# Attention: the maximum's three parts on 96 rows, moved by two transfers a half, and the denominators' reciprocal and spreading later in the round

### What is the reference?

```python
# x: (8, 512, 128).  Three layers, D = 128, 16 heads of 8:
x = x + 0.5 * ffn(layernorm(x), ...)      # holds an attention and a routed MLP of 8 experts
x = x + attn(layernorm(x), W_q, W_k, W_v, W_o)
x = x + 0.5 * ffn(layernorm(x), ...)      # the same weights

# the attention in each of the three (with rope in the second, biases in the others)
scores = einsum('blhd,bshd->bhls', q, k) / sqrt(8)
weights = softmax(scores, axis=-1)        # over 512 keys, less the row's maximum
out = einsum('bhls,bshd->blhd', weights, v).reshape(B, L, 128) @ W_o.T
```

### Which lines change?

The 32 columns of maxima of a half are first repeated by GpSimd to 96, so that the transposition puts them on 96 partitions, three times over. Each third then becomes another of the three parts; a small table of factors (`part_marks`), loaded with the weights, tells the partitions apart. The three parts of one member then lie on 48 neighbouring partitions, and one transfer moves them into three rows of `q_stack`: two transfers a half. GpSimd's splitting has a multiplication by that table in the middle. The table's load is one more of the weights' loads, and GpSimd waits for the projection's stores ahead of its first splitting. Apart from that, VectorE's reciprocal of the denominators goes from unit 4 of a round to unit 12, and in SyncE's program the spreading comes behind the loading of the first half of the next stack instead of ahead of it.

```diff
--- before.py
+++ after.py
...
@@ -190,6 +191,7 @@
         (k.gate_w[:, 0:EXPERTS], a["gate_w"]), (k.gate_w[:, EXPERTS:], a["coef_w"]),
         (k.res[:], a["mlp"][EXPERTS]), (k.gate_b[:], a["gate_b"]), (k.rank[:], a["rank"]),
         (k.up_to[:], a["up_to"]), (k.row_marks[:], a["row_marks"]), (k.slot_marks[:], a["slot_marks"]),
+        (k.part_marks[:], a["part_marks"]),
     ]
     for dst, src in loads:
         sp.dma_start(dst, src).then_inc(loaded, 16)
@@ -681,6 +683,7 @@
     KT = TPB
     MAXES = HEADS * TPB
     HM = MAXES // 2
+    MR = PARTS * HM
     HQ = SEQ // 2
     LAG = 24
     PV_LAG = 3
@@ -715,14 +718,16 @@
         o_den = sb("o_den", [P, SEQ])
         den = sb("den", [P, SEQ // DH])
         maxes = k.maxes
-        m_row = sb("m_row", [HM, P])
-        m_rest = sb("m_rest", [HM, P])
-        m_part = sb("m_part", [HM, 2, PARTS, P], BF16)
+        m_thrice = sb("m_thrice", [P, MR])
+        m_row = sb("m_row", [MR, P])
+        m_rest = sb("m_rest", [MR, P])
+        m_high = sb("m_high", [MR, 2, P], BF16)
+        m_part = sb("m_part", [MR, 2, P], BF16)
         *loaded, v_loaded = loads
         o_zeroed = sem("o_zeroed")
         q_scored, q_maxed = map(sem, ("q_scored", "q_maxed"))
-        m_turned, m_moved, m_first, m_less, m_second, m_split = map(sem, (
-            "m_turned", "m_moved", "m_first", "m_less", "m_second", "m_split"))
+        m_repeated, m_turned, m_moved, m_less, m_second, m_split = map(sem, (
+            "m_repeated", "m_turned", "m_moved", "m_less", "m_second", "m_split"))
         m_loaded = [sem("m_loaded0"), sem("m_loaded1")]
         k_scored, exp_done, pv_done, o_moved = map(sem, ("k_scored", "exp_done", "pv_done", "o_moved"))
         o_stored, n_loaded, d_loaded, d_inverted, d_stored, d_spread, o_free = map(sem, (
@@ -746,12 +751,10 @@
         def load_max(sp, b, half):
 
             sp.wait_ge(m_split, 2 * b + half + 1)
-            for i in range(PARTS):
-                for m in range(2):
-                    at = m * ROW_TILE + MAX_ROW + i
-                    sp.dma_start(k.q_stack[b % 2][at:at + 1, half * PAIRS // 2:(half + 1) * PAIRS // 2, :],
-                                 m_part[m * HM // 2:(m + 1) * HM // 2, half, i, :]
-                                 ).then_inc(m_loaded[half], 16)
+            for m in range(2):
+                at = m * ROW_TILE + MAX_ROW
+                sp.dma_start(k.q_stack[b % 2][at:at + PARTS, half * PAIRS // 2:(half + 1) * PAIRS // 2, :],
+                             m_part[m * MR // 2:(m + 1) * MR // 2, half, :]).then_inc(m_loaded[half], 16)
 
         o_rows = k.o_dram.rearrange("(g c) (j t) -> j g c t", g=4, j=GROUPS)[:, :, 0:VW, :]
@@ -796,14 +799,14 @@
                     if r >= 2:
                         sp.wait_ge(pv_done, BLOCKS // 2 * (r - 1))
                     load_v(k, sp, r, r % 2, v_loaded)
-                if r >= 2:
-                    spread(sp, r - 1)
                 if r < BATCH - 1:
                     if r >= 1:
                         sp.wait_ge(k_scored, UNITS * (r - 1) + UNITS // 2)
                     else:
                         sp.wait_ge(loaded[0], 16 * STACK_LOADS)
                     load_stack(sp, r + 1, 0)
+                if r >= 2:
+                    spread(sp, r - 1)
                 if r < BATCH:
                     load_max(sp, r, 0)
                 if r < BATCH - 1:
@@ -851,21 +854,20 @@
 
             def turn_maxes(b, half):
 
-                pe.wait_ge(q_maxed, UNITS * b + UNITS // 2 * (half + 1))
+                pe.wait_ge(m_repeated, 2 * b + half + 1)
                 moved = GROUPS * (b - 1) + 2 if half == 0 else GROUPS * b
                 if moved > 0:
                     pe.wait_ge(o_moved, moved)
-                pe.transpose(ps_o[0:HM, 1, 0:P], maxes[:, half * HM:(half + 1) * HM],
-                             k.ident[:]).then_inc(m_turned, 1)
+                pe.transpose(ps_o[0:MR, 1, 0:P], m_thrice[:], k.ident[:]).then_inc(m_turned, 1)
 
             def score_keys(b, v):
 
                 j, kt, two = v // 8, v % 8 // 2, v % 2
                 pair = 2 * j + two
                 if v == 0:
-                    pe.wait_ge(m_loaded[0], 16 * 2 * PARTS * (b + 1))
+                    pe.wait_ge(m_loaded[0], 16 * 2 * (b + 1))
                 if v == UNITS // 2:
-                    pe.wait_ge(m_loaded[1], 16 * 2 * PARTS * (b + 1))
+                    pe.wait_ge(m_loaded[1], 16 * 2 * (b + 1))
                 await_ring("keys", b * UNITS + v)
                 out = ring_slot("keys", b * UNITS + v)
                 for m in range(2):
@@ -941,7 +943,7 @@
                         dve.wait_ge(q_scored, UNITS * r + w + 1)
                         dve.tensor_reduce(by_pair[:, half, :, c], ring_slot("queries", r * UNITS + w), AX.X,
                                           ALU.max).then_inc(q_maxed, 1)
-                    if r >= 2 and w == 4:
+                    if r >= 2 and w == 12:
                         dve.wait_ge(d_loaded, 16 * GROUPS * (r - 1))
                         dve.reciprocal(den[:], den[:]).then_inc(d_inverted, 1)
@@ -974,11 +976,9 @@
                 act.wait_ge(m_turned, idx + 1)
                 if idx >= 1:
                     act.wait_ge(m_split, idx)
-                act.mul(m_row[:], ps_o[0:HM, 1, 0:P], -1.0).then_inc(m_first, 1)
-                if b >= 1:
-                    act.wait_ge(m_loaded[half], 16 * 2 * PARTS * b)
-                act.wait_ge(m_first, idx + 1)
-                act.mul(m_part[:, half, 0, :], ps_o[0:HM, 1, 0:P], -1.0).then_inc(m_moved, 1)
+                act.mul(m_row[:], ps_o[0:MR, 1, 0:P], -1.0)
+                act.activation(m_high[:, 0], ps_o[0:MR, 1, 0:P], ACT.Identity,
+                               scale=k.part_marks[0:MR, 0:1]).then_inc(m_moved, 1)
 
             for r in range(BATCH + 1):
                 for w, two in units_of(r):
@@ -1005,14 +1005,19 @@
             def split(b, half):
 
                 idx = 2 * b + half
+                pool.wait_ge(q_maxed, UNITS * b + UNITS // 2 * (half + 1))
+                pool.tensor_copy(m_thrice[:].rearrange("p (m i c) -> p m i c", m=2, i=PARTS),
+                                 maxes[:, half * HM:(half + 1) * HM].rearrange("p (m c) -> p m c", m=2).unsqueeze(
+                                     2).to_broadcast([P, 2, PARTS, HM // 2])).then_inc(m_repeated, 1)
                 pool.wait_ge(m_moved, idx + 1)
-                pool.tensor_tensor(m_rest[:], m_row[:], m_part[:, half, 0, :],
-                                   ALU.subtract).then_inc(m_less, 1)
-                pool.tensor_tensor(m_part[:, half, 1, :], m_row[:], m_part[:, half, 0, :],
-                                   ALU.subtract).then_inc(m_second, 1)
+                pool.tensor_tensor(m_rest[:], m_row[:], m_high[:, 0], ALU.subtract).then_inc(m_less, 1)
                 pool.wait_ge(m_less, idx + 1)
+                pool.tensor_scalar(m_high[:, 1], m_rest[:], k.part_marks[0:MR, 1:2], None,
+                                   ALU.mult).then_inc(m_second, 1)
                 pool.wait_ge(m_second, idx + 1)
-                pool.tensor_tensor(m_part[:, half, 2, :], m_rest[:], m_part[:, half, 1, :],
+                if b >= 1:
+                    pool.wait_ge(m_loaded[half], 16 * 2 * b)
+                pool.tensor_tensor(m_part[:, half], m_rest[:], m_high[:, 1],
                                    ALU.subtract).then_inc(m_split, 1)
 
             def divide(b):
@@ -1027,6 +1032,8 @@
                                    ALU.add).then_inc(biased, 1)
                 pool.wait_ge(biased, 1)
             pool.sem_inc(o_free, 1)
+            for sem_, value in stores:
+                pool.wait_ge(sem_, value)
             for r in range(BATCH + 1):
                 if r >= 1:
                     split(r - 1, 1)
@@ -1541,7 +1548,9 @@
     import numpy as np
 
     f = np.float32
+    part = np.arange(P)[:, None] % (PARTS * PAIRS * TPB // 2) // (PAIRS * TPB // 2)
     return {
+        "part_marks": (part > np.arange(2)).astype(f) * np.array([-1, 1], f),
         "ones": np.stack([np.triu(np.ones((P, P), f), 1), np.ones((P, P), f)], 1),
         "rank": np.tile(np.arange(EXPERTS, 0, -1, dtype=f), (P, 1)),
         "up_to": np.tile(np.tril(np.ones((EXPERTS, EXPERTS), f)), (P, 1, 1)),
```

More of the change, by code:

```diff
@@ L91, in __init__ @@
         self.marks = sb("marks", [P, 2, P])
+        self.part_marks = sb("part_marks", [P, 2])
         self.before_ones = sb("before_ones", [P, P], BF16)
@@ L159, in _ @@
             dve.wait_ge(zeroed, 2)
-WEIGHT_LOADS = 15
+WEIGHT_LOADS = 16
 def by_member(ap):
```

### Where does the old version spend its time?

How to read it: one execution, slowest core, us unless ns; L and a number is a source line. 1 busy time by engine, 2 the same in 40 slices (tenths; PEclk the granted TensorE clock), 3 DMA queues, 4 the chain that set the end, 5 groups by cost and what they waited for, 6 DMA issues and landing times. The chain is left out here.

```text
span 1925.4 us, 31795 instructions
## 1 busy us (share of the span) xinstructions
PE 1470.6 (76%) x11904; PEld 617.3 (32%) x11904; DVE 1320.9 (69%) x1900; ACT 1116.2 (58%) x1538; POOL 418.4 (22%) x473
## 2 busy tenths in 40 slices
PE   2478888888588948388888887347888888858894
PEld 2212222222557944112222222221222222255794
DVE  6898888883572237888888882789888888356222
ACT  6347777778233424267777776534777777823342
POOL 3500000000165535300000000250000000016554
PEclk9868998989589978688899899577899988958997
DMA  7512222211012732412122211051222221001275
GB/s 203 200 65 59 62 62 62 61 46 22 16 54 92 219 114 79 159 50 60 60 60 61 59 42 33 7 201 62 61 62 60 62 60 46 21 18 52 90 214 166
DMA packets 105995, 153.20 MB, mean 80 GB/s; under 512 B 27099, under 2 KB 75115, under 8 KB 104994
## 3 DMA queue, kind: packets, MB, share of 16 engines
q1 hardware_dynamic: 100866, 142.91, 24.7%
q0 software_dynamic: 4992, 8.45, 1.3%
HBM read 99.78 MB, written 52.15 MB: 79 GB/s over the span
## 5 line engine op out<-in xcount | busy, mean ns | idle before, releaser
L942 DVE TENSOR_REDUCE maxes<-f_att_ring 128x2 f32<-128x1024 f32 x512 | 606.8, 1220 | 85.7 <-PE f_att_ring L848 76.8
L990 ACT ACTIVATE f_att_probs<-f_att_ring 128x1024 f32<-128x1024 f32 x512 | 515.9, 1027 | 177.7 <-PE f_att_ring L873 170.5
L894 PE MATMUL f_att_ps_o<-f_att_probs,v 128*9 128x256 f32 x4096 | 334.9, 401 | 3.5 <-ACT f_att_probs L990 3.4
L942 DVE TENSOR_REDUCE maxes<-a_att_ring 128x2 f32<-128x1024 f32 x256 | 303.6, 1220 | 44.9 <-PE a_att_ring L848 40.3
L990 ACT ACTIVATE a_att_probs<-a_att_ring 128x1024 f32<-128x1024 f32 x256 | 258.1, 1026 | 90.5 <-PE a_att_ring L873 86.8
L873 PE MATMUL f_att_ring<-q_stack,k_stack 51*128 51x512 bf16 x1024 | 211.9, 410 | 78.8 <-DMA q_stack<-f_att_m_part 55.7
L848 PE MATMUL f_att_ring<-k_stack,q_stack 48*128 48x512 bf16 x1024 | 219.6, 426 | 65.4 <-PEq L1487 28.6
L894 PE MATMUL a_att_ps_o<-a_att_probs,v 128*9 128x256 f32 x2048 | 168.1, 403 | 1.6 <-ACT a_att_probs L990 1.6
L873 PEld LDWEIGHTS f_att_ring<-q_stack,k_stack 51*128 51x128 bf16 x1024 | 49.7, 94 | 311.0 <-DVE maxes L942 134.3
L1297 ACT ACTIVATE f_moe_hidden<-f_moe_psh,f_moe_weights 128x256 f32<-128x256 f32 x184 | 76.8, 470 | 122.0 <-PE f_moe_psh L1244 118.7
L873 PE MATMUL a_att_ring<-q_stack,k_stack 51*128 51x512 bf16 x512 | 105.9, 410 | 41.3 <-DMA q_stack<-a_att_m_part 31.0
(11 more groups left out here) (180 smaller groups left out, 1696.0 us busy)
## 6 DMA issues: line engine op xcount, KB each, us to landing
f_moe_weights<-in_mlp SPq DMA_DIRECT2D x46, 578.0 KB, 4.4
q_stack<-q_dram SPq DMA_DIRECT2D x96, 96.0 KB
k_stack<-k_dram SPq DMA_DIRECT2D x96, 96.0 KB
v<-v_dram SPq DMA_DIRECT2D x24, 288.0 KB, 3.0
q_dram<-f_proj_part SPq DMA_DIRECT2D x16, 384.0 KB, 2.8
k_dram<-f_proj_part SPq DMA_DIRECT2D x16, 384.0 KB, 2.6
q_stack<-q_dram SPq DMA_DIRECT2D x96, 64.0 KB
k_stack<-k_dram SPq DMA_DIRECT2D x96, 64.0 KB
```

Source lines behind the costliest of these rows:

```text
L894: last = pe.matmul(ps_o[32 * g:32 * g + VW, j % 2, q], v_sb[b % 2][:, kt, 4 * j + g, :], probs[:, (8 * j + 2 * kt + g // 2) % PROBS, g % 2 ...
L942: dve.tensor_reduce(by_pair[:, half, :, c], ring_slot("queries", r * UNITS + w), AX.X, ALU.max).then_inc(q_maxed, 1)
L990: act.activation(probs[:, v % PROBS], ring_slot("keys", b * UNITS + v), ACT.Exp, scale=SCALE).then_inc(exp_done, 1)
```

### What were the times without the change?

| what | value |
|---|---|
| time, median of 3 runs | 1931.08 us (1926.67 to 1932.68) |
| the profiled execution | 1927.6 us, span 1925.4 us |
| TensorE matmul busy | 1470.6 us (76%) |
| VectorE busy | 1320.9 us (69%) |
| ScalarE busy | 1116.2 us (58%) |
| GpSimd busy | 418.4 us (22%) |
| row maxima, line 942, x512 and x256 | 1220 ns each |
| exponentials, line 990, x512 and x256 | 1027 and 1026 ns each |

### What happened to the run time?

Slower: a run takes 2.7% more time than it did.

The changed kernel took 1981.37 us (median of 4 runs, 1980.02 to 1983.35) against 1929.68 us for the kernel before in the same comparison: ratio 1.0269, 95% interval 1.0249 to 1.0289. It is slower by about 52 us. The profiled execution of the changed kernel has a span of 1978.6 us.

What follows compares the result with a forecast made beforehand. Attention was taken as paced by VectorE, except where TensorE stops twice a round for the maxima. 2.5 + 1.1 - 0.5 - 0.8 = 2.3 us in 21 rounds, 48 us off 1931, gave 1883 us, between 1848 and 1918 in 8 of 10.

Steps and rivals of the forecast that it cites:

- at about 907, just where the copy is wanted: First half, GpSimd: the division, delayed by the late reciprocal and spreading, ends at about 907, when TensorE's transposition needs the copy.
- 0.8 us a round: First half: charge for TensorE waiting on GpSimd's copy behind the division, in each of 21 full rounds.
- some 3 us in all, together with scatter: Whole kernel: some 3 us taken back for clock and queue scatter, cancelling the gain of 3 end rounds without a division.
- The way to the other side: Transposition: division ends 4 us late, later maxima use up the shorter issue; -0.9 us a round, about 1950 us; slower 0.09.
- (2.5 + 1.1 - 0.5): Each full round: 2.5 us second-half gain, 1.1 us first-half gain for VectorE, minus 0.5 us for the reciprocal.
- VectorE's wait for the denominators: Second half, ahead of the reciprocal: 2.06 us, ending before the maxima's copies do, so moving it gives nothing by itself.
- A charge for its 0.55 us: VectorE: the reciprocal, hidden before, may now fall on VectorE at work; minus 0.5 us a round.
- one of the two stops in each round for the maxima's transfers would go: First half: TensorE's 1.69 us stop should nearly go, 2.5 us less issue against about 0.2 us for a third GpSimd step.
- The second half was to gain 2.5 us: Second half: two copies at 0.62 us take 1.24 us instead of 3.72, so the keys start about 2.5 us sooner.

### Why was the prediction wrong?

The prediction was 1883 us, faster; the kernel took 1981 us, slower by 52 us, outside the range.

**The main cause.** The change brings about 47 us (1882.9 us against 1930.4), and loses about 98 us to one order on GpSimd: the division of an earlier batch stands ahead of the copy that TensorE's transposition now needs, and the late spreading of the denominators makes that division late. TensorE stood still there with 69.8 us of idle matmul in 21 stops, all but 2.9 us of it in the 18 that have a division ahead, and ran at less than the full clock after the stop that was looked at. With only GpSimd's order changed, so that the copy and the splitting come first, the kernel took 1882.9 us and these stops were 2.9 us. With the reciprocal and the spreading put back instead, it took 1885.0 us. Either alone turns 2.7% slower into 2.3% faster.

**The step that failed.** The prediction put the end of the division "at about 907, just where the copy is wanted", and charged 0.8 us a round. That is 19.6 us after the round's first load of numerators (887.38). In the changed kernel the division ended 931.92 - 907.99 = 23.9 us after that load, 4.3 us later than forecast, and TensorE stood 3.74 us. The forecast reads as if the spreading followed the issuing of the twelve stack loads at once and went as fast as before, when its store took 896.94 - 894.37 = 2.6 us with no loads ahead. In the changed kernel the store waited for the reciprocal until 923.48, 3.5 us after the loads' last issue had ended, and then took 3.7 us. The steady rounds of the second attention, from one load of denominators to the next, are 50.9 us in the changed kernel and 44.5 us with GpSimd's order changed: 6.4 us a round, not 0.8. The stops of those five rounds were 3.74, 4.66, 4.59, 5.47 and 3.17 us, 4.3 us on average. The other 2.1 us came with them. The slow clock behind a stop is the part seen (0.66 on average for 5 us), for which the sum had only some 3 us in all, together with scatter; how much of the 2.1 us it makes up stays open.

**What makes the division late.** The reciprocal at unit 12 is not needed for it: with the reciprocal alone put back the kernel still took 1977.9 us, with the spreading alone put back ahead of the stack loads 1913.6 us. The 32 KB store of the denominators took 1.5 us with no loads just ahead and 7.2 us right behind twelve of them, and the second transfer of the spreading waits for it. So behind the loads the second transfer went out 19.2 us after the first load of numerators with the late reciprocal and 19.3 us with the early one. The reciprocal's place does count once the spreading is ahead of the loads: 1913.6 us with it at unit 12, 1885.0 us with it at unit 4. The Trainium skill, "DMA: Bandwidth & Descriptors", section "Queues, rings and completion order", says that each DMA engine consumes the descriptors of a ring in ring order. These times agree; no run tells waiting in the ring from sharing the engines' speed.

**The way to the other side was the one that came.** The prediction named it: the spread lands behind the stack loads, the division ends 4 us late, TensorE stands still every round, 1950 us. Mechanism and stop were right (3.74 us in the round shown); it was given too little chance. By its terms it set (2.5 + 1.1 - 0.5) x 21 = 65 us of gain against 4 x 21 = 84 us of stops; measured were about 47 and 98. The late placement needs no copy to do harm: in the kernel before, put in alone, it cost 47 us (1977.7 us), since the splitting of the maxima stands behind the division too. With the 96 rows and two transfers it cost 96 us.

**What was right.** VectorE's wait for the denominators lies inside the stretch that the maxima's transfers end, and moving the reciprocal gave nothing: with the spreading late, 1981.4 us with it late and 1977.9 us with it early (ratios 1.0269 and 1.0265). A charge for its 0.55 us does not show between the two fast kernels, 1882.9 us with it late and 1885.0 us with it early, which differ in GpSimd's order and the spreading too. That one of the two stops in each round for the maxima's transfers would go was right as well: 48 became 24.

**What was mis-sized.** The second half was to gain 2.5 us, four issues of 0.62 us. In the round shown it gained 4.89 - 3.55 = 1.3 us: a transfer of 48 partitions takes 1.56 / 2 = 0.78 us to issue where one of 16 took 0.62, and TensorE resumes 914.14 - 912.15 = 2.0 us after the last issue, not 1.2. Two transfers instead of six, on the same 96 rows, were worth 44.6 us (1927.5 against 1882.9 us), 1.9 us for each of 24 batches; the prediction had 3.6. That the kernel with GpSimd's order changed lands on the predicted 1883 us is chance: gain and charge were both too large there.

### What carries over to other kernels?

When a step is put in ahead of an instruction that the bottleneck engine issues in order, look at what stands before that step on its own engine, and at what that in turn waits for. A job that could be late at no cost has a deadline from then on; putting it behind the new step was the cheap cure here. A small transfer right behind a batch of large ones took several times as long here, so a transfer's duration read in one place of a queue need not hold in another. And two changes that each look free should be tried in all four combinations: the late reciprocal showed no cost behind the late spreading and 28.6 us without it.

### What was not expected of the hardware?

- One 32 KB store took 1.5 us when nothing had been issued for some 8 us, and 7.2 us right behind twelve loads, whose last issue had ended just before. The maxima's two small transfers, put behind the same loads, took 7.3 us to TensorE's resumption; with no loads ahead, in the other half of a round, they took 3.55.
- A stop of 3.74 us was followed by 5 us at a mean granted clock of 0.66, in which VectorE was busy for 2.75 us. Taking 66.9 us of such stops away shortened the kernel by 98 us.
- Issuing a transfer three times as large (12 KB for 4 KB) took 0.78 us for 0.62, so two of them cost 1.56 us of the queue where six cost 3.72.
